# One-hot rows of the first edge stage on ScalarE, copied turned per pair, with one pair in eight summed unsplit

**Trace summary.** One profiled execution on the slowest core, in us unless ns is written; L12 is line 12 of the kernel. 1 busy time (PEld: TensorE's weight loads), 2 busy tenths in 40 slices (PEclk: granted clock), 3 DMA queues, 4 the chain that ended last, 5 costly groups with the idle time before them and its releaser, 6 DMA issues. The chain is left out here.

```text
span 1767.5 us, 32314 instructions
## 1 busy us (share of the span) xinstructions
PE 1493.6 (85%) x8350; PEld 995.5 (56%) x8351; DVE 1190.7 (67%) x2477; ACT 542.0 (31%) x1468; POOL 735.9 (42%) x788
## 2 busy tenths in 40 slices
PE   2979999999999999979999699947877777777771
PEld 1446666666666666644656688835555555555551
DVE  5358888888888888882434322247778777787778
ACT  0334444444444444430221122222222222222210
POOL 2025555555555555520000100047666666766620
PEclk9999999999999999999999699967788898988876
DMA  3246666666666666666000044433333333333441
GB/s 122 93 126 175 172 175 173 178 177 171 174 172 177 173 179 170 170 163 217 1 1 1 6 142 148 148 111 101 89 93 88 83 86 89 92 84 87 85 44 58
DMA packets 156186, 211.78 MB, mean 120 GB/s; under 512 B 65444, under 2 KB 116840, under 8 KB 155368
## 3 DMA queue, kind: packets, MB, share of 16 engines
q0 software_dynamic: 45056, 139.90, 30.3%
q1 hardware_dynamic: 107672, 64.97, 12.6%
q10 hardware_dynamic: 3408, 6.29, 0.9%
HBM read 181.66 MB, written 29.43 MB: 119 GB/s over the span
## 5 line engine op out<-in xcount | busy, mean ns | idle before, releaser
L604 POOL DMA_INDIRECT G<-A_table,ixr x352 | 345.9, 983 | 306.6 <-DVE hs L652 220.1
L1180 POOL DMA_INDIRECT G<-L_table,ixr x352 | 353.3, 1004 | 169.6 <-issue 95.8
L1418 PE MATMUL pw<-G,ohf 128*128 128x264 f32 x704 | 277.7, 498 | 79.3 <-DVE G L1229 55.6
L644 DVE TENSOR_TENSOR G<-pz,G 128x1024 f32<-128x1024 f32 x176 | 214.8, 1221 | 56.4 <-PE pz L744 56.4
L742 PE MATMUL pz<-w1e,ep 128*128 128x512 f32 x704 | 233.9, 413 | 14.1 <-ACT ohT L687 3.7
L744 PE MATMUL pz<-B,ohT 128*128 x704 | 219.3, 393 | 0.0
L1418 PEld LDWEIGHTS pw<-G,ohf 128*128 128x128 f32 x704 | 131.7, 230 | 111.6 <-issue 57.1
L742 PEld LDWEIGHTS pz<-w1e,ep 128*128 128x128 f32 x704 | 119.3, 189 | 99.1 <-DVE G L644 62.4
L752 PE MATMUL pp<-hf,oh 128*128 128x512 f32 x352 | 165.2, 592 | 0.0
L708 ACT ACTIVATE ep<-ef 128x512 fp32r<-128x512 f32 x89 | 55.9, 629 | 353.1 <-PE pz L744 351.0
L1084 PE MATMUL pr<-wt,xTs 128*128 128x264 f32 x640 | 149.0, 392 | 1.2 <-DVEq L1035 1.2
(11 more groups left out here) (202 smaller groups left out, 2088.0 us busy)
## 6 DMA issues: line engine op xcount, KB each, us to landing
ef<-in_efT SPq DMA_DIRECT2D x178, 128.0 KB, 2.9
L_table<-row SPq DMA_DIRECT2D x20, 1056.0 KB, 4.6
G<-A_table,ixr POOLq DMA_INDIRECT x352, 3.7
G<-L_table,ixr POOLq DMA_INDIRECT x352, 2.8
A_table<-Ab ACTq DMA_DIRECT2D x20, 256.0 KB, 2.0
meta_b<-in_meta SPq DMA_DIRECT2D x184, 4.0 KB, 2.7
xT<-in_xT SPq DMA_DIRECT2D x1, 2560.0 KB, 9.2
xTs<-in_xT SPq DMA_DIRECT2D x1, 2560.0 KB, 15.3
```

Of the source, the lines that this page charges most:

```text
L604: pool.indirect_dma_start(G[:, j % GR, :], None, A_dram, bass.IndirectOffsetOnAxis(ap=ixr[:, j:j + 1], axis=0)).then_inc(g_in[j % GR], 16)
L644: dve.tensor_tensor(G[:, at:at + 2, :], pz[:, k % 2 * 2:k % 2 * 2 + 2, :], G[:, at:at + 2, :], ALU.add).then_inc(z_summed, 1)
L1180: pool.indirect_dma_start(G[:, b, j, :], None, T_dram, bass.IndirectOffsetOnAxis(ap=ixr[:, b, j:j + 1], axis=0)).then_inc(g_in[b][j], 16)
L1418: last = mm(pw[:, j // 2 % 2, 0:ROW], ohf[:, 1 - b, j, :], G[:, 1 - b, j, :], start=(j % 2 == 0), stop=(j % 2 == 1))
```

**Timings so far.**

| what | value |
|---|---|
| median of 3 runs | 1767.76 us |
| profiled execution, own time | 1769.23 us |
| its span in the trace | 1767.5 us |
| busy in the span: TensorE products, weight loads | 1493.6 us (85%), 995.5 us (56%) |
| VectorE, ScalarE, GpSimd | 1190.7 us (67%), 542.0 us (31%), 735.9 us (42%) |
| busy from 70 to 780 us: TensorE products, VectorE, ScalarE, GpSimd | 680.12, 561.60, 326.09, 355.49 us |
| granted TensorE clock from 70 to 780 us | 1.00 of full speed |

**Task.**

```python
# 2500 nodes x 256, 40000 edges sorted by target, 64 edge features, hidden 512
edge_input = jnp.concatenate([node_features[src_idx], node_features[tgt_idx], edge_features], axis=-1)
h = jax.nn.relu(edge_input @ W1 + b1)
messages = h @ W2 + b2
aggregated = jax.ops.segment_sum(messages, tgt_idx, num_segments=NUM_NODES)
...
x = _layernorm(x + node_features + node_update)   # the second layer, attention by edge type, follows
```

**Change tried.** The one-hot rows move from VectorE to ScalarE, in two operations: the absolute distance of the column number to the edge's target (one per tile), then relu(1 - distance) over a pair. The turned copies are made per pair of tiles (one activation, one degree sum for both) instead of four activations per two pairs. Only pair 7 of eight is summed unsplit; before it was every odd pair. The split parts get a buffer for each parity (`hb`), and the lags of nearly all stages grow. The degree sums are cleared ahead, since every second column is no longer written.

```diff
+WHOLE = (7,)
...
+def wait_rows(eng, split, whole, it, k, ago=0):
+
+    it, k = it + (k - ago) // PU, (k - ago) % PU
+    of = [j for j in range(PU) if (j in WHOLE) == (k in WHOLE)]
+    v = it * len(of) + (of.index(k) + 1)
+    if not isinstance(v, int) or v > 0:
+        eng.wait_ge(whole if k in WHOLE else split, v)
...
@@ -514,21 +525,17 @@
             ep = sb(ctx, "ep", [P, 2, CE * P], F32R)
             oh = sb(ctx, "oh0", [P, U, P], F32R)
             ohT = sb(ctx, "ohT0", [P, 8, P], F32R)
-            hs = sb(ctx, "hs", [P, 2, 2, HID], F32R)
+            away = sb(ctx, "away", [P, 2, 2, P])
+            hb = sb(ctx, "hb", [P, 2, 2, 2, HID], F32R)
             hf = sb(ctx, "hf", [P, 2, HID])
-            pt = psum(ctx, "pt", [P, 2, 4, P])
+            pt = psum(ctx, "pt", [P, 2, 2, P])
             pz = psum(ctx, "pz", [P, 4, HID])
             pp = psum(ctx, "pp", [P, 2, HID])
             g_in = [gather_sem(f"g_in{j}") for j in range(GR)]
             e_high, e_split = sem(ctx, "e_high"), sem(ctx, "e_split")
-            (ix_copied, gate, prepared, prep, oh_made, turned, ohT_made, z_made, z_summed, h_high, h_split, h_whole, p_made, p_added) = (
-                sem(ctx, n) for n in ("ix_copied", "gate", "prepared", "prep", "oh_made", "turned", "ohT_made", "z_made",
+            (ix_copied, gate, prepared, prep, away_made, oh_made, turned, ohT_made, z_made, z_summed, h_high, h_split, h_whole, p_made, p_added) = (
+                sem(ctx, n) for n in ("ix_copied", "gate", "prepared", "prep", "away_made", "oh_made", "turned", "ohT_made", "z_made",
                                       "z_summed", "h_high", "h_split", "h_whole", "p_made", "p_added"))
-
-            def wait_relu(eng, it, k, ago=0):
-                v = it * (PU // 2) + (k // 2 + 1 - ago // 2)
-                if not isinstance(v, int) or v > 0:
-                    eng.wait_ge((h_split, h_whole)[k % 2], v)
 
             def chunk_of(c):
                 at = c * CE % U
@@ -599,7 +606,7 @@
                             for j in js:
                                 if j % 2 == 0:
                                     pool.sem_inc(gate, 1)
-                                    wait_relu(pool, it, j // 2, ago=GR // 2)
+                                    wait_rows(pool, h_split, h_whole, it, j // 2, ago=GR // 2)
                                     pool.sem_inc(gate, 1)
                                 pool.indirect_dma_start(G[:, j % GR, :], None, A_dram,
                                                         bass.IndirectOffsetOnAxis(ap=ixr[:, j:j + 1], axis=0)
@@ -626,15 +633,9 @@
                         dve.wait_ge(prep, (it + 1) * 4)
                         dve.sem_inc(prepared, 1)
 
-                    def one_hots(it, k):
+                    def prepare_next(it, k):
                         if k == 4:
                             prepare(it + 1)
-                        if k % 2:
-                            return
-                        wait_pair(dve, p_made, it, k, ago=PU - 1)
-                        dve.tensor_tensor(oh[:, 2 * k:2 * k + 4, :], m.iota[:, :].unsqueeze(1).to_broadcast([P, 4, P]),
-                                          m.dl[:, bass.ds(it * U + 2 * k, 4)].unsqueeze(2).to_broadcast([P, 4, P]),
-                                          ALU.is_equal).then_inc(oh_made, 1)
 
                     def add_rows(it, k):
                         wait_pair(dve, z_made, it, k)
@@ -645,11 +646,11 @@
                                           ).then_inc(z_summed, 1)
 
                     def low_part(it, k):
-                        if k % 2:
+                        if k in WHOLE:
                             return
                         at = 2 * k % GR
-                        dve.wait_ge(h_high, it * (PU // 2) + (k // 2 + 1))
-                        dve.scalar_tensor_tensor(hs[:, 1, :, :], G[:, at:at + 2, :], 0.0, hs[:, 0, :, :],
+                        wait_rows(dve, h_high, None, it, k)
+                        dve.scalar_tensor_tensor(hb[:, k % 2, 1, :, :], G[:, at:at + 2, :], 0.0, hb[:, k % 2, 0, :, :],
                                                  ALU.max, ALU.subtract).then_inc(h_split, 1)
 
                     def accumulate(it, k):
@@ -672,30 +673,39 @@
 
                     prepare(0)
                     low_of_edges(0, 0)
-                    run_skewed(dve, [(one_hots, 0), (accumulate, 5), (add_rows, 2), (split_next, 0), (low_part, 3)])
+                    run_skewed(dve, [(prepare_next, 0), (accumulate, 6), (add_rows, 3), (split_next, 2), (low_part, 4)])
 
                 @block.scalar
                 def _(act):
+                    def distances(it, k):
+                        if k == 0:
+                            act.wait_ge(prepared, it + 1)
+                        for i in range(2):
+                            last = nc.scalar.activation(away[:, k % 2, i, :], m.iota[:, :], ACT.Abs, scale=-1.0,
+                                                        bias=m.dl[:, bass.ds(it * U + 2 * k + i, 1)])
+                        last.then_inc(away_made, 1)
+
+                    def one_hots(it, k):
+                        wait_pair(act, away_made, it, k)
+                        wait_pair(act, p_made, it, k, ago=PU)
+                        nc.scalar.activation(oh[:, 2 * k:2 * k + 2, :], away[:, k % 2, :, :], ACT.Relu, scale=-1.0,
+                                             bias=m.ones[:, 0:1]).then_inc(oh_made, 1)
+
                     def copy_turned(it, k):
-                        if k % 2:
-                            return
-                        for i in range(4):
-                            j = 2 * k + i
-                            if i == 0:
-                                act.wait_ge(turned, it * (U // 4) + (k // 2 + 1))
-                                wait_pair(act, z_made, it, k, ago=3)
-                            last = nc.scalar.activation(ohT[:, j % 8, :], pt[:, k // 2 % 2, i, :], ACT.Copy,
-                                                        accum_out=m.degs[:, bass.ds(it * U + j, 1)])
-                        last.then_inc(ohT_made, 1)
+                        at = 2 * k % 8
+                        wait_pair(act, turned, it, k)
+                        wait_pair(act, z_made, it, k, ago=4)
+                        nc.scalar.activation(ohT[:, at:at + 2, :], pt[:, k % 2, :, :], ACT.Copy,
+                                             accum_out=m.degs[:, bass.ds(it * U + 2 * k, 1)]).then_inc(ohT_made, 1)
 
                     def relu(it, k):
                         at = 2 * k % GR
                         wait_pair(act, z_summed, it, k)
                         wait_pair(act, p_made, it, k, ago=2)
-                        if k % 2:
+                        if k in WHOLE:
                             nc.scalar.activation(hf[:, :, :], G[:, at:at + 2, :], ACT.Relu).then_inc(h_whole, 1)
                         else:
-                            nc.scalar.activation(hs[:, 0, :, :], G[:, at:at + 2, :], ACT.Relu).then_inc(h_high, 1)
+                            nc.scalar.activation(hb[:, k % 2, 0, :, :], G[:, at:at + 2, :], ACT.Relu).then_inc(h_high, 1)
 
                     def high_of_edges(it, c):
                         for k in range(2 * c, 2 * c + 2):
@@ -708,24 +718,21 @@
                         nc.scalar.activation(ep[:, c % 2, :], chunk_of(c), ACT.Copy).then_inc(e_high, 1)
 
                     def split_next(it, k):
-                        if k % 2 == 0:
-                            high_of_edges(it, k // 2 + 1)
+                        if k % 2:
+                            high_of_edges(it, (k + 1) // 2)
 
                     high_of_edges(0, 0)
-                    run_skewed(act, [(copy_turned, 1), (relu, 3), (split_next, 0)])
+                    run_skewed(act, [(split_next, 2), (copy_turned, 2), (distances, 0), (one_hots, 1), (relu, 4)])
 
                 @block.tensor
                 def _(pe):
                     regs = [pe.alloc_register(f"nt_p{j}") for j in range(U)]
 
                     def turn(it, k):
-                        if k % 2:
-                            return
-                        pe.wait_ge(oh_made, it * (U // 4) + (k // 2 + 1))
-                        if not isinstance(it, int) or it * (U // 4) + k // 2 >= 2:
-                            pe.wait_ge(ohT_made, it * (U // 4) + (k // 2 - 1))
-                        for i in range(4):
-                            last = pe.transpose(pt[:, k // 2 % 2, i, :], oh[:, 2 * k + i, :].bitcast(F32), m.ident[:, :])
+                        wait_pair(pe, oh_made, it, k)
+                        wait_pair(pe, ohT_made, it, k, ago=2)
+                        for i in range(2):
+                            last = pe.transpose(pt[:, k % 2, i, :], oh[:, 2 * k + i, :].bitcast(F32), m.ident[:, :])
                         last.then_inc(turned, 1)
 
                     def preact(it, k):
@@ -734,7 +741,7 @@
                         nt = pe.snap(regs[2 * k], min_val=0, max_val=NT - 1)
```

(19 more changed lines are left out.)

**After the run.** Faster: a run takes 2.9% less time than it did.

The changed kernel takes 1715.56 us (median of 4 runs, 1714.99 to 1715.72) against 1766.99 us: ratio 0.9707, 95% interval 0.9695 to 0.9719. The span of the profiled execution falls from 1767.5 to 1713.3 us, by 54.2 us. VectorE's last addition into the sums of the first edge stage starts at 783.75 us before and at 723.34 us after, so the stage ends 60.4 us earlier; all that follows it, the same program in both, takes 983.8 us before and 990.0 us after, and gives 6.2 us back.

What follows compares the result with a forecast made beforehand. The prediction took VectorE to bound the first edge stage: 26.5 us of work plus 0.5 us of waits, 27 us an iteration, 2.7 us less over 22 iterations, about 60 us saved, giving 1707 us, range 1685 to 1752.

Steps and rivals of the forecast that it cites:

- The longer lags take VectorE's waits away: First edge stage: low part one step behind its relu, relu one behind its row addition; both VectorE waits (56.4, 57.3 us) mostly go.
- VectorE's work grows by about 1 us an iteration: First edge stage: VectorE loses four one-hot builds (2.7 us), gains three low parts (3.7 us), from 25.5 to about 26.5 us.
- The forecast iteration of 27 us: First edge stage: VectorE's 26.5 us of work plus 0.5 us of remaining waits, 2.7 us less per iteration, times 22.
- TensorE loses 2 us an iteration and ScalarE stays below VectorE: First edge stage: four products fall from 592 to 421 ns, some 2 us; ScalarE rises from 14.8 to about 23.5 us.
- the bound of 23.5 us: ScalarE's work per edge-stage iteration: 14.8 us plus 8.7 us for sixteen distances (0.27 us each at most) and eight relus.
- A long ScalarE program that delays the relus ends near 1832 us: Edge stage rival: VectorE keeps its waits, 0.9 + 2.0 us an iteration added, 64 us; any slower outcome had chance 0.15.
- The ring of gathered rows may hold the stage at 28 us an iteration: Edge stage, milder loss: gathered rows mostly released by the later low part, some 28 us an iteration, 1730 us; no own chance.
- Later stages stay as they are: After the first edge stage: no change in time claimed.

**Why the prediction was right in its time and wrong in its reason.**

The main cause of the gain is the order of ScalarE's program, not the work that the change moves. In the kernel before, ScalarE's split of the edge features sat at the end of its step and stood there for a product of TensorE that came a step later (288.6 us of the 540 us from 150 to 690 us), with the turned copies and the split pair's relu queued behind it. The change puts that operation at the front of a later step. That move alone, in the kernel before, gives 1703.0 us; the changed kernel with that one operation put back takes 1828.8 us. The four corners, in us:

| | four pairs in eight unsplit, one-hots on VectorE | one pair in eight unsplit, one-hots on ScalarE |
|---|---|---|
| split at the end of the step | 1767.0 | 1828.8 |
| split moved | 1703.0 | 1715.6 |

So the order is worth 64 us under the old work and 113 us under the new. The moved work costs 62 us under the old order and 13 us under the new one. The right column holds the rest of the change too: the longer lags, the turned copies per pair and the buffers by parity. Its upper corner ran at a granted clock of 0.97 from 150 to 690 us, the other three at 1.00, so a part of the 113 and of the 62 us may be the clock's.

Step by step, of the forecast of 1707 us (range 1685 to 1752):

- *The longer lags take VectorE's waits away.* This step failed. The waits did go, from 57.3 to 2.0 us ahead of the low parts and from 56.4 to 16.9 us ahead of the row additions. But row addition, relu, low part and sum all lag by exactly one pair more than before, so that they stand to one another as they did: the relu and the low part share a step, one behind the row addition, in both kernels (the forecast had the low part a step behind its relu). What differs is the split's place, of which the forecast doesn't speak. With the longer lags kept and the split put back, the low parts wait 70.6 us for the relus from 150 to 690 us, against 46.4 us in the kernel before. With the split moved and no other lag changed, they wait 0.0 us, while the row additions still wait 36.9 us, for a TensorE that is then full. That the measured time lies in the range is therefore luck: the change holds a move that the forecast missed, and without that move it takes 1828.8 us.
- *VectorE's work grows by about 1 us an iteration.* Right: 443.75 of 540 us at 30.2 us an iteration is 24.9 us, 507.27 of 540 at 27.3 us is 25.6 us. The forecast iteration of 27 us was 27.3 us, but by misses that offset one another: 26.5 us of work and 0.5 us of waits were 25.6 and 1.7 us. The forecast's 25.5 us of work before was too high (the 710 us that it divided hold some work of other stages), and its iteration before too low: it took 29.7 us from the gathers' span over 22 iterations, while the repeated index copies stand 30.2 us apart (the first gathers run ahead of the loop).
- *TensorE loses 2 us an iteration and ScalarE stays below VectorE.* Both hold. The products of the sums take 215.4 us with one pair in eight unsplit and 260.2 us with four, in the two kernels that differ in that alone: 2.0 us an iteration. ScalarE has 421.22 of 540 us, 21.3 us an iteration, under the bound of 23.5 us. Two misses offset one another in that bound: a distance took 391 ns on average, not 272 ns at most, and the turned copies per pair, 176 of 384 ns instead of 352 of 272 ns, save time that the forecast left out. But TensorE's relief was worth nothing, since its busy time before, which the forecast took as it stood, was no limit. The same products that fill 522.81 of 540 us before, 29.3 us an iteration, fit into 27.1 us once the split is moved. With the order mended and four pairs in eight unsplit, TensorE is full at 27.0 to 27.1 us; with one in eight, VectorE is 94% busy at 27.3 us. The moved work only exchanges the limiting engine. With the edge split moved, splitting more pairs with the one-hots left on VectorE took 1732.4 us, and moving the one-hots with four pairs unsplit 1702.6 us, against 1703.0 us without either.
- *A long ScalarE program that delays the relus ends near 1832 us.* This way exists, and the changed kernel escapes it by the moved split alone: with it put back, 1828.8 us. The forecast's price came close, but not all of its reason is the forecast's: beside the low parts' 70.6 us of waits, TensorE waits 70.0 us in the same stretch for one-hots that stand behind the split too.
- *The ring of gathered rows may hold the stage at 28 us an iteration.* It doesn't: VectorE's row additions wait 10.0 us in all for gathers, over the 22 iterations.
- *Later stages stay as they are.* They took 6.2 us longer, which is most of the distance between the forecast and the measured time: the edge stage's end moved by 60.4 us, as forecast, but the kernel by 54.2 us in the profiled runs.

What stays open: of the 13 us between the changed kernel and the two fastest ones, only a part lies in the edge stage. That stage ends at 723.34 us with the change, at 718.39 us in the kernel before with the split moved, at 722.35 us in the changed kernel with four pairs unsplit. The rest lies in later, unchanged code (see below). And the moved split has two halves, on ScalarE and on VectorE; VectorE's half alone wasn't tried; in the kernel before, VectorE stood only 2.9 us in all ahead of that operation.

**What to carry to other kernels.**

When a change reorders an engine's program besides moving work, time the reorder by itself: here it gave 64 us, and with the work that came with it the kernel is 13 us slower than with the reorder alone, of which 5 us lie in the stage that was changed. Look for an engine that is far from full and yet stands long at one line: ScalarE, 47% busy before (254.34 of 540 us), waited 288.6 us at an operation whose result TensorE uses only steps later, and what the other engines needed at once stood behind it. Compare lags between stages, not their size: a stage that lags one pair more gains nothing if its source does too.

**What the runs showed of the hardware.**

A TensorE that reads as 97% busy had room: the same products took 29.3 us of busy time an iteration before and 27.1 us with the split moved, at a granted clock of 1.00 (its 2.4 GHz level) in both stretches. The Trainium skill, "Perfetto Trace Analysis", section "Tensor Engine Instruction (MATMUL, LD_WEIGHTS)", says that a product's end is estimated in the profile rather than seen; that fits these two numbers.

Unchanged code doesn't take the same time. From the end of the edge stage to the end of the span it took 983.8 us before, 990.0 us with the change and 990.5 us with the split put back, but 981.6 us in the kernel before with the split moved, 979.6 us in the changed kernel with four pairs unsplit and 982.2 us with the one-hots on VectorE. The granted clock in the 350 us that begin 550 us after the stage's end goes with it: 0.88 before, 0.85 and 0.84 in the two that took 990 us, 0.88, 0.89 and 0.88 in the others. The levels are 1.2 and 2.4 GHz, and TensorE is busy only 75% there (262.54 of 350 us with the change). Whether the clock makes these stretches longer, or their gaps let it fall, no run here tells.

The distances, relus and copies on ScalarE load no table between 100 and 724 us, though they alternate. The Trainium skill, "ScalarE: Activation LUTs", section "Table sets: the hidden batching unit", says that relu, copy and abs are part of every table set; the trace agrees.
